# Scans of second halves that begin at one, with the carried state multiplied into their first decay on GpSimd

## The diff under test

The scans of a second half begin at 1.0 instead of at `hlast`. Their first decay is replaced by decay times `hlast`: ScalarE writes the decays of second halves from column 1 on, and once per group a small tile `first` with the 16 first decays; GpSimd multiplies `first` by `hlast` into column 0 of `da`, three steps ahead. The scan waits for this product (`s_cr`) instead of for `hlast` (`s_hl`). Besides, on TensorE the second convolution transpose (`pe_trc`, step 5) and the transposes behind the second norm (`pe_otr`, steps 24 and 25) move behind that step's sum, ScalarE copies both of the latter in step 24 with a softplus between them, its last skip product moves from step 23 to 21, the store of `x2T` moves from step 25 to 27, and VectorE's extra signal `s_res` behind the residual goes.

```diff
 def act_exp(e, k):
+            h = c % HV
             if p == 0:
                 ...
+                if h:
+                    e.wait_ge(s_cr, S * (c // HV))
+                    e.activation(first[:, g, :], a_neg[:, g, :], ACT.Exp, scale=delta[:, g, 0:1]).then_inc(s_dec, 1)
             for q in range(Q):
-                e.activation(da[:, k % DR, q, :], delta[:, g, :], ACT.Exp,
+                e.activation(da[:, k % DR, q, h:], delta[:, g, h:], ACT.Exp,
                              scale=a_neg[:, g, n:n + 1]).then_inc(s_da, 1)
 def dve_scan(e, k):
             if c % HV:
-                e.wait_ge(s_hl, S * (c // HV) + i + 1)
+                e.wait_ge(s_cr, S * (c // HV) + i + 1)
                 ...
-                                     hlast[:, g, n:n + 1] if c % HV else 0.0, ALU.mult, ALU.add).then_inc(s_scan, 1)
+                                     float(c % HV), ALU.mult, ALU.add).then_inc(s_scan, 1)
 def dve_residual(e, c, kk):
-            e.wait_ge(out, n + 1)
-            e.nop().then_inc(s_res, 1)
 def pool_times_c(e, k):
             if c % HV == 0:
+                e.wait_ge(s_cr, S * (c // HV))
                 e.tensor_copy(hlast[:, g, Q * p:Q * p + Q], hs[:, k % HR, :, CH - 1]).then_inc(s_hl, 1)
+def pool_carry(e, k):
+            c, i = divmod(k, S)
+            g, p = divmod(i, NP)
+            e.wait_ge(s_scan, Q * (k - DR + 1))
+            e.wait_ge(s_dec, G * (c // HV) + g + 1)
+            e.wait_ge(s_hl, S * (c // HV) + i + 1)
+            e.tensor_tensor(da[:, k % DR, :, 0], first[:, g, Q * p:Q * p + Q], hlast[:, g, Q * p:Q * p + Q],
+                            ALU.mult).then_inc(s_cr, 1)
 def gpsimd(e):
+                        if (k + LD) // S % HV and k + LD < S * NQ:      # LD = 3
+                            pool_carry(e, k + LD)
                         pool_times_c(e, k)
 def tensor(e):                       # pe_sum(e, k - 2) stands between the old and the new places
-                    if s in (3, 5) and c and on(c + 2):
-                        pe_trc(e, c + 2, s // 2 - 1)
+                    if s == 3 and c and on(c + 2):
+                        pe_trc(e, c + 2, 0)
                     ...
-                    if s in (24, 25) and on(c - 1):
-                        pe_otr(e, c - 1, s - 24)
                     ...
+                    if s == 5 and c and on(c + 2):
+                        pe_trc(e, c + 2, 1)
                     ...
+                    if s in (24, 25) and on(c - 1):
+                        pe_otr(e, c - 1, s - 24)
 def scalar(e):
-                    if s in (24, 25) and on(c - 1):
-                        act_otr(e, c - 1, s - 24)
+                    if s == 24 and on(c - 1):
+                        act_otr(e, c - 1, 0)
                     if s == 24 and on(c + 1):
                         act_softplus(e, c + 1, 0)
+                    if s == 24 and on(c - 1):
+                        act_otr(e, c - 1, 1)
                     ...
                     if s == 21:
                         act_yt(e, c, 1)
-                    if s == 23:
                         act_skip(e, c, 3)
 def sync(e):
-                    if s == 25 and on(c - 1):
-                        sp_x2(e, c - 1)
                     ...
+                    if s == 27 and on(c - 1):
+                        sp_x2(e, c - 1)
```

More of the change, by code:

```diff
@@ L62, in mamba_moe @@
     QC = G * NR
-    DR, HR, XR, BR, UR = 6, 5, 6, 8, 2
+    DR, HR, XR, BR, UR, LD = 6, 5, 6, 8, 2, 3
     assert HV == 2 and KD == 2 and FX == 96 and N == 16 and F == P and G == 4 and S == 32
@@ L126, in mamba_moe @@
         hlast = sb("hlast", [P, G, N])
+        first = sb("first", [P, G, N])
         ygT = sb("ygT", [P, G, CH])
@@ L187, in mamba_moe @@
                                                            sem("s_y0"), sem("s_hc"), sem("s_y"), sem("s_gm"))
+        s_dec, s_cr = sem("s_dec"), sem("s_cr")
         s_pa, s_pa_out, s_pb, s_pb_out = sem("s_pa"), sem("s_pa_out"), sem("s_pb"), sem("s_pb_out")
@@ L196, in mamba_moe @@
             sem("s_xcd"), sem("s_bd"))
-        s_res, s_st2, s_mv2, s_ve2, s_rs2, s_neg2, s_sh2, s_xn2 = (
-            sem("s_res"), sem("s_st2"), sem("s_mv2"), sem("s_ve2"), sem("s_rs2"), sem("s_neg2"), sem("s_sh2"),
+        s_st2, s_mv2, s_ve2, s_rs2, s_neg2, s_sh2, s_xn2 = (
+            sem("s_st2"), sem("s_mv2"), sem("s_ve2"), sem("s_rs2"), sem("s_neg2"), sem("s_sh2"),
             sem("s_xn2"))
@@ L707, in act_norm2 @@
             e.wait_ge(s_sh2, c + 1)
-            e.wait_ge(s_res, 2 * (c + 1))
+            for kk in range(2):
+                e.wait_ge(*released("res", c, kk))
             if on(c - 1):
@@ L797, in scalar @@
                         act_yt(e, c - 1, 3)
-                    if s in (3, 5) and c and on(c + 2):
-                        act_trc(e, c + 2, s // 2 - 1)
+                    if s == 3 and c and on(c + 2):
+                        act_trc(e, c + 2, 0)
+                    if s == 5 and c and on(c + 2):
+                        act_trc(e, c + 2, 1)
                     if s == 6:
@@ L957, in dve_stats2 @@
         def dve_stats2(e, c, kk):
-            e.wait_ge(s_res, 2 * c + kk + 1)
+            e.wait_ge(*released("res", c, kk))
             for t in (2 * kk, 2 * kk + 1):
```

## The program it belongs to

```python
delta = softplus(dt @ dt_proj_w + dt_proj_b)
dA = exp(delta[..., None] * A)                      # decay of each state
BX = delta[..., None] * Bm[:, :, None, :] * xc[..., None]
def comb(c1, c2):
    a1, b1 = c1
    a2, b2 = c2
    return (a1 * a2, b1 * a2 + b2)
_, hs = associative_scan(comb, (dA, BX), axis=1)    # h[t] = dA[t] * h[t-1] + BX[t]
y = einsum('blen,bln->ble', hs, Cm) + D * xc
x = x + (y * silu(z)) @ out_proj_w.T
x = x + ffn(layernorm(x))
# ffn: shared squared-ReLU part, and a routed part whose weights are truncated to 0 or 1
```

## The kernel as it stood

| | |
|---|---|
| time, median of 3 | 1640.04 us (1639.39 to 1646.95) |
| profiled execution: own time, span | 1638.6 us, 1636.5 us |
| PE busy, share of the span | 1457.5 us, 89% |
| DVE busy | 1507.8 us, 92% |
| POOL busy | 1375.4 us, 84% |
| ACT busy | 1254.7 us, 77% |
| chain that ended last, by engine | DVE 35%, PE 20%, ACT 18%, issue 16%, POOL 9% |

### Its profile

One profiled execution on the slowest core, in us unless ns is written; L12 is line 12 of the kernel. 1 busy time (PEld: TensorE's weight loads), 2 busy tenths in 40 slices (PEclk: granted clock), 3 DMA queues, 4 the chain that ended last, 5 costly groups with the idle time before them and its releaser, 6 DMA issues.

```text
span 1636.5 us, 38560 instructions
## 1 busy us (share of the span) xinstructions
PE 1457.5 (89%) x15138; PEld 1125.8 (69%) x15138; DVE 1507.8 (92%) x1773; ACT 1254.7 (77%) x2068; POOL 1375.4 (84%) x992
## 2 busy tenths in 40 slices
PE   7788989899899989999899998989999998998776
PEld 4566767676776767777677776767777676776665
DVE  4889999999999999999999999999999999998884
ACT  6878687886869779796887968788696977877651
POOL 2689788988889888997889988898898988889782
PEclk9999999999999999999999999999999999999998
DMA  4103022040311304021040301204031120402101
GB/s 145 66 2 118 14 67 91 3 156 2 118 40 41 117 3 156 1 93 66 3 155 3 133 25 55 104 4 156 2 118 40 41 105 3 143 1 93 65 14 40
DMA packets 78506, 106.41 MB, mean 65 GB/s; under 512 B 42289, under 2 KB 67761, under 8 KB 70130
## 3 DMA queue, kind: packets, MB, share of 16 engines
q1 hardware_dynamic: 78322, 103.92, 18.7%
HBM read 86.10 MB, written 17.30 MB: 63 GB/s over the span
## 4 chain that ended last, share of the span: by engine, by line
DVE 35%; PE 20%; ACT 18%; issue 16%; POOL 9%; DVEq 1%; SPq 1%; DMA 0%; ACTq 0%; POOLq 0%
DVE hs L906 31%; PE BX L231 10%; ACT da L577 8%; POOL hs L1191 7%; PE Y L280 4%; PE Y L255 2%; PE PB L328 2%; ACT xp L612 1%; DVE st L918 1%; ACT ygT L704 1%; ACT x2n L713 1%; ACT u L682 1%; DVE x L1003 1%; ACT u L680 1%; ACT L654 1%
## 5 line engine op out<-in xcount | busy, mean ns | idle before, releaser
L1191 POOL TENSOR_TENSOR hs<-hs,cb 128x1024 f32<-128x1024 f32 x512 | 1207.4, 2364 | 144.6 <-DVE hs L906 122.7
L577 ACT ACTIVATE da<-delta,a_neg 128x512 f32<-128x512 f32 x1024 | 666.1, 713 | 47.4 <-DVE hs L906 47.0
L906 DVE TENSOR_TENSOR_SCAN hs<-da,hlast,BX 128x512 f32<-128x512 f32 x512 | 613.6, 1261 | 40.3 <-PE BX L231 34.2
L906 DVE TENSOR_TENSOR_SCAN hs<-da,BX 128x512 f32<-128x512 f32 x512 | 582.8, 1201 | 41.0 <-PE BX L231 35.0
L255 PEld LDWEIGHTS Y<-ident,hs 128*128 128x128 f32 x4096 | 472.0, 142 | 86.6 <-issue 66.0
L255 PE MATMUL Y<-ident,hs 128*128 128x128 f32 x4096 | 518.9, 275 | 2.9 <-POOL hs L1191 2.0
L231 PE MATMUL BX<-bd,uT 32*128 32x128 f32 x8192 | 302.0, 284 | 114.5 <-DVE hs L906 113.6
L231 PEld LDWEIGHTS BX<-bd,uT 32*128 32x128 f32 x8192 | 253.0, 187 | 172.6 <-DVE hs L906 166.2
L280 PE MATMUL Y<-xnT,w_in 128*128 128x512 f32 x240 | 118.7, 617 | 2.1 <-ACT gate L630 2.0
L305 PE MATMUL PA<-w_in,xnT 128*128 128x512 f32 x240 | 115.5, 603 | 0.0
L612 ACT ACTIVATE xp<-Y 128x512 f32<-128x512 f32 x60 | 35.9, 599 | 97.2 <-PE Y L280 96.6
(11 more groups left out here) (176 smaller groups left out, 1505.6 us busy)
## 6 DMA issues: line engine op xcount, KB each, us to landing
cb<-c_scratch SPq DMA_DIRECT2D x64, 1024.0 KB, 4.8
x<-in_x SPq DMA_DIRECT2D x16, 512.0 KB, 3.9
x_scratch<-x2T SPq DMA_DIRECT2D x16, 512.0 KB, 3.0
xt<-in_x SPq DMA_DIRECT2D x15, 512.0 KB, 4.6
bd<-bt SPq DMA_DIRECT2D x480, 1.0 KB
out<-x SPq DMA_DIRECT2D x15, 512.0 KB, 2.9
w_in<-in_in_wT SPq DMA_DIRECT2D x1, 1024.0 KB, 8.5
c_scratch<-dbc SPq DMA_DIRECT2D x64, 8.0 KB, 1.5
```

What stands on the lines that cost most here:

```text
L577: e.activation(da[:, k % DR, q, :], delta[:, g, :], ACT.Exp, scale=a_neg[:, g, n:n + 1]).then_inc(s_da, 1)
L906: e.tensor_tensor_scan(hs[:, k % HR, q, :], da[:, k % DR, q, :], BX[:, :].rearrange("p (t n) -> p n t", n=RT)[:, n % RT, :], hlast[:, g, n ...
L1191: e.tensor_tensor(hs[:, k % HR, :, :], hs[:, k % HR, :, :], cb[:, Q * p:Q * p + Q, :], ALU.mult).then_inc(s_hc, 1)
```

## A guess before measuring

The prediction took VectorE to set the pace, its scans alternating with TensorE's BX refills. From 1640 us it took 22 for shorter scans and 0 for the rest: 1618 us, range 1606 to 1636 us.

## On the chip

Run time went down by 2.6%.

The kernel after the change takes 1598.77 us (1596.78 to 1602.77) against 1642.2 us before in the same comparison: the ratio is 0.9736 (95% interval 0.9704 to 0.9768), 43 us less. The profiled execution took 1596.78 us, with a span of 1594.7 us; the one before had 1636.5 us, so 41.8 us are there to be found between the two traces.

The account below looks back on a forecast made before the run.

Parts of the forecast that it names:

- the shorter scan: VectorE, second halves: 512 scans starting from a constant save 60 ns each, 30.7 us; round from 6.09 to 5.85 us.
- GpSimd had time for the products: GpSimd, second halves: 32 products near 188 ns raise busy time from 82.76 to about 89 us, fitting narrowly under 93.6.
- the last term of the sum: Moved jobs and dropped signal behind the residual: about 1 us in all, within the uncertainty, entered as 0.
- sixteen times 6.09 us: Second half: sixteen BX rounds of four scans make 97.4 us, nearly the whole stretch.
- the quarter that was taken off the scans' gain: Second halves: about three quarters of 30.7 us reaches the end, since other waits come forward and late GpSimd stops VectorE sooner.
- the 22 us that the prediction had for the scans: Whole kernel: the part of the scans' 30.7 us expected to reach the end, some 22 us.
- The strongest way to the other side: GpSimd, second halves: products take 0.4 us or more, half about 99 us, kernel about 1654 us; slower by over 0.5%: 0.06.

## Looking back

### Why the prediction was wrong

The forecast was 1618 us, 22 us less, with a range from 1606 to 1636 us. Measured were 1598.77 us, 43 us less: right in direction, but only half of the size.

The main cause of the outcome is the shorter scan. In the changed kernel's trace it gives 26.9 of the 38.9 us by which chunks 1 to 13 became shorter, before what is lost again at steps 3 and 5; alone it made the kernel 29.7 us faster, part of which was luck, as told below. This step of the prediction was right: one BX tile serves four scans, VectorE and TensorE alternate in a round of 6.09 us, a scan that begins with a constant takes 1201 instead of 1261 ns, and the round fell to 5.85 us. GpSimd had time for the products: 198 ns each, and leaving them out of the changed kernel gained 0.9 us in 13 chunks.

The step that failed most is the last term of the sum: "the moved jobs and the dropped signal behind the residual I count as about 1 us in all". Everything but the scan part, by itself, took 0.9894 of the time before (0.9854 to 0.9935), 17.4 us less. It has three pieces, each read by steps of the scans in chunks 1 to 13. Dropping VectorE's wait for its own residual gave 5.3 us; the trace before had shown that wait as idle time in front of a scan and put it down to BX. Moving a convolution transpose behind the sum at step 5 gave 6.3 us, 0.49 us in nearly every chunk: it waited for a copy of ScalarE, and the sum and the next BX stood behind it. Moving the transposes behind the second norm took away a pause of TensorE of 1.20 us, after which, in some second halves, its granted clock fell to about half and that step lasted 5.2 instead of 3.72 us; that is 4.4 us in the profiled execution before, where it happened three times, and seven times 1.5 us, about 10 us, where it happened in all seven. In time the pieces are less clear than in the steps. With the dropped signal alone the kernel took 0.9984 of the time before (0.9962 to 1.0006), no clear saving, because in its trace the clock fell in all seven second halves and took back what the steps had gained. With the transposes behind the second norm alone it took 0.9974 (0.9950 to 0.9997), and with the whole of TensorE's order 0.9910 (0.9878 to 0.9943); the convolution transpose was moved only together with the others and is told apart by its step.

Part of this was open to sight. The rounds were computed as sixteen times 6.09 us, 97.4 us, and a second half was taken for nearly filled by them, since its window was set at 97.30 us. That window, and the 97.20 us of the first half, did not begin at the halves' first scans. From first scan to first scan the second half that was looked at lasted 98.5 us, others 100.0 us, and first halves 95.3 to 95.7 us, where sixteen rounds of 5.85 us make 93.6 us. The difference, 1 to 2.6 us in each of chunks 1 to 13, was the room that the moved jobs had, and it was not looked for.

The second step that failed is the reason for the quarter that was taken off the scans' gain, namely that a late GpSimd would stop VectorE. With the scan part alone about a quarter was indeed given back, some 0.95 us of each second half's 3.84 us. But the products, left out of the changed kernel, were worth only 0.12 us at step 3. What the trace shows instead is TensorE waiting for ScalarE: 9.2 instead of 5.5 us in all for the copy of uT at step 3, and 1.44 instead of 1.20 us for x2n at step 24 of each second half. The moved transposes take the loss behind x2n away again; that at steps 3 and 5 stays. Why uT is waited for longer was not followed, and the small exponentials that the change adds on ScalarE were never left out.

That the scan part alone took 0.9819 of the time before (0.9780 to 0.9859), 29.7 us less and nearly the full 30.7 us, is partly luck. In its trace the clock did not fall in any second half, though the pause was there and longer. Of the 28.1 us between the two profiled spans (1636.5 and 1608.4 us) that is 4.4 us; the 23.7 us that remain are close to the 22 us that the prediction had for the scans.

The strongest way to the other side, products of 0.4 us or more, did not come: the trace has 198 ns, and GpSimd is busy 88.33 of 94.25 us of a second half.

What the change gives back: in the changed kernel step 3 takes 0.20 us more in first halves and 0.35 us more in second halves than the scans explain, step 5 of second halves 0.17 us more than the shorter scans and the moved transpose together would leave, and step 29 of first halves 0.46 us more, where TensorE waits for GpSimd's multiplication. TensorE's timeline at that step in the changed kernel (start us, us, what [idle before, releaser]):

```profile
895.73 1.09 PE L257 MATMUL Y<-ident,hs 128*128 128x128 f32 x8 [0.56 <-POOL hs L1203]
896.75 1.17 PE L233 MATMUL BX<-bd,uT 32*128 32x128 f32 x32
```

The sum, and with it BX, comes 0.56 us late; GpSimd is now the next limit at the end of first halves. ScalarE's own reordering and the later store were not tried by themselves. By the steps, TensorE's order alone (11.1 us) and the dropped signal (5.3 us at its two steps) already make up the 16.1 us of everything but the scan part, so their net is about nothing. But they seem to move the loss: in first halves TensorE's order alone left step 27 at 3.98 and step 29 at about 3.62 us, and with everything but the scan part these took 3.61 and 4.13 us. So the wait for GpSimd at step 29 does not come from TensorE's order alone, nor from the products.

### What to carry to other kernels

Where a kernel repeats a round, compute the round's floor from the rows, multiply, and compare with the stretch's measured length: what is left over names the steps at which a reordering can pay, and a list of step lengths finds them. On an engine that runs in order, a job that waits for another engine should stand behind the work that others wait for, not ahead of it; here moving one that waited 0.30 us shortened its step by 0.49 us. A saving on the engine that sets the pace stops where another chain sets a step's length: the scans alone gave about 19 of their 27 us in 13 chunks. The 256 jobs of 198 ns that went to a neighbour, 88% busy with them, cost about 1 us; whether such jobs are waited for is told by the steps, not by the busy share. And a total can agree with a deduction by luck, as the scan part's did; the steps show it.

### What the runs showed of the hardware

- A scan on VectorE that reads its initial value through a pointer took 60 ns longer than one with a constant (1261 and 1201 ns over 512 scans each), whether the constant was 0.0 or 1.0, and the start-to-start time of two scans fell by the same, from 2.37 to 2.25 us for a step without other work.
- VectorE's wait for its own last result, with an empty instruction that signals it, cost 0.12 to 0.26 us each time, read from the steps of the kernel with both left out. The Trainium skill, page "VectorE: DVE Perf Modes", section "The DRAIN you can't avoid", has copies with a semaphore after each in the same time as copies with one at the end; here a wait and an empty instruction stood behind the operation, they went away together, and no run tells which of the two cost the time.
- A pause of TensorE at the same step was followed by a fall of the granted clock to about half in three of seven second halves (pause of 1.20 us, kernel before), in all seven (1.20 us, signal dropped) or in none (1.44 us, scan part alone); first halves, with 1.44 us, had none either. So a longer pause did not make a fall likelier, and what decides it is open. Where the clock fell, the next step lasted 1.5 us longer. Seven such falls are 10 us, of the 15 us over which the runs of the kernel before spread.
